# Mixture-of-experts stage: tokens in chunks of 512, 384 and 384 in place of five of 256, down products woven between gate and up products

**Profile.** One profiled execution on the slowest core, in us unless ns is written; L12 is line 12 of the kernel. 1 busy time (PEld: TensorE's weight loads), 2 busy tenths in 40 slices (PEclk: granted clock), 3 DMA queues, 4 the chain that ended last, 5 costly groups with the idle time before them and its releaser, 6 DMA issues. The chain is left out here.

```text
span 2870.4 us, 48365 instructions
## 1 busy us (share of the span) xinstructions
PE 2393.8 (83%) x15726; PEld 1889.4 (66%) x15726; DVE 2202.7 (77%) x3230; ACT 1796.2 (63%) x3358; POOL 1793.9 (62%) x837
## 2 busy tenths in 40 slices
PE   7799989989989989989999976426888898898891
PEld 2466666666666666666666665326888888888891
DVE  0698888888898888888898899567567567567554
ACT  3688878778788788778788886202334334334334
POOL 0787887887787887887888887111443443433424
PEclk9999999999999999999999989657999999999996
DMA  2112112112112111121111121102132132122116
GB/s 65 52 38 67 60 53 67 60 53 67 52 61 67 49 64 61 51 67 51 63 60 59 52 67 52 59 0 67 31 78 56 31 77 58 31 74 60 31 16 242
DMA packets 84421, 170.11 MB, mean 59 GB/s; under 512 B 8480, under 2 KB 52000, under 8 KB 84144
## 3 DMA queue, kind: packets, MB, share of 16 engines
q1 hardware_dynamic: 68784, 145.72, 14.9%
q0 software_dynamic: 15360, 20.98, 4.6%
HBM read 130.49 MB, written 36.18 MB: 58 GB/s over the span
## 5 line engine op out<-in xcount | busy, mean ns | idle before, releaser
L347 POOL TENSOR_TENSOR dbu<-du,b_all 128x2048 f32<-128x2048 f32 x256 | 1161.2, 4542 | 168.5 <-DVE hst L532 168.5
L426 ACT ACTIVATE da<-delta,a_neg 128x512 f32<-128x512 f32 x1024 | 706.0, 691 | 258.8 <-DVE hst L532 252.7
L532 DVE TENSOR_TENSOR_SCAN hst<-da,dbu 128x512 f32<-128x512 f32 x512 | 601.2, 1210 | 133.0 <-ACT da L426 130.6
L532 DVE TENSOR_TENSOR_SCAN hst<-da,carry,dbu 128x512 f32<-128x512 f32 x512 | 631.3, 1269 | 53.8 <-ACT da L426 51.8
L617 PEld LDWEIGHTS w<-ident,hst 128*128 128x128 f32 x2048 | 233.2, 142 | 416.8 <-ACT hTC L414 270.8
L1367 PE MATMUL gu<-x_part,w_part 128*128 128x256 f32 x3840 | 483.1, 285 | 24.3 <-DVE silu L1207 15.4
L1367 PEld LDWEIGHTS gu<-x_part,w_part 128*128 128x128 f32 x3840 | 468.3, 193 | 28.9 <-DVE silu L1207 18.4
L617 PE MATMUL w<-ident,hst 128*128 128x128 f32 x2048 | 325.4, 282 | 193.0 <-ACT hTC L414 166.4
L510 DVE SCALAR_TENSOR_TENSOR yacc<-hd,c_tok,yacc 128x512 f32<-128x512 f32 x512 | 376.2, 735 | 69.5 <-PE hd L617 67.8
L1114 POOL DMA_INDIRECT acc_dram<-eo,token x80 | 129.4, 1617 | 458.2 <-ACT eo L1309 432.2
L555 PE MATMUL gen<-xT,w_u 128*128 128x512 f32 x768 | 395.0, 605 | 14.4 <-DVE w_u L495 12.9
(11 more groups left out here) (183 smaller groups left out, 2851.5 us busy)
## 6 DMA issues: line engine op xcount, KB each, us to landing
b_all<-b_rows SPq DMA_DIRECT2D x128, 512.0 KB, 3.7
xT<-in_xT SPq DMA_DIRECT2D x16, 514.0 KB, 5.1
x_rows<-in_x SPq DMA_DIRECT2D x16, 512.0 KB, 4.9
x_dram<-x SPq DMA_DIRECT2D x16, 512.0 KB, 3.1
acc_dram<-x SPq DMA_DIRECT2D x16, 512.0 KB, 5.3
w_raw<-in_wg SPq DMA_DIRECT2D x8, 1024.0 KB
w_raw<-in_wu SPq DMA_DIRECT2D x8, 1024.0 KB
w_raw<-in_wd SPq DMA_DIRECT2D x8, 1024.0 KB
```

Source lines behind the costliest of these rows:

```text
L347: nc.gpsimd.tensor_tensor(dbu[DBU[n]][:], du[parity][:], b_n, ALU.mult).then_inc(dbu_ready, 1)
L426: nc.scalar.activation(da_bank[t % 2][:], delta[parity][:, t, :], ACT.Exp, scale=a_neg[:, t, n:n + 1]).then_inc(da_ready, 1)
L532: nc.vector.tensor_tensor_scan(hst[DBU[n]][:, t, :], da_bank[t % 2][:], dbu[DBU[n]][:, t, :], initial, ALU.mult, ALU.add).then_inc(scanned, 1)
```

**Old kernel.**

| | before |
|---|---|
| median of 3 runs | 2871.32 us (2870.43 to 2873.97) |
| the profiled execution | 2872.2 us, span 2870.4 us |
| TensorE matmul busy over the span | 2393.8 us (83%) |
| VectorE busy | 2202.7 us (77%) |
| ScalarE, GpSimd busy | 1796.2 us, 1793.9 us |
| mean granted TensorE clock | 0.943 |
| 2250 to 2350 us (experts): TensorE, VectorE busy | 88.02 us, 68.05 us |
| 2250 to 2350 us: granted clock | 0.96 |
| first gate and up product of expert 0 | at 1968.42 us |

**Computes.**

```python
E, K, CF, D, F = 8, 2, 1.25, 256, 1024          # N = 8192 tokens, float32
capacity = max(1, int(CF * N / E))               # 1280
...
disp = jnp.zeros((E, capacity + 1, D), x.dtype).at[se, pos].set(xf[st])
disp = disp[:, :capacity]
g = jnp.einsum('ecd,edf->ecf', disp, wg)
u = jnp.einsum('ecd,edf->ecf', disp, wu)
eo = jnp.einsum('ecf,efd->ecd', jax.nn.silu(g) * u, wd)
gathered = eo[se, jnp.minimum(pos, capacity - 1)]
contrib = gathered * (sw * keep.astype(x.dtype))[:, None]
out = jnp.zeros_like(xf).at[st].add(contrib)
```

**Change tried.** The tile count per chunk becomes 4, 3, 3, so that gate and up matmuls are 512 or 384 wide and there are 24 steps of them per expert in place of 40. Gate and up have a PSUM bank each, two pairs deep. The down matmuls of one hidden block of one chunk (12 or 9 of them) run three steps behind the gate and up step that made their input; they accumulate over the 8 hidden blocks in one set of two banks, and the hidden parts lie in a ring of six. Over the seam between two experts the last three down steps of an expert follow the first gate and up steps of the next. The token units 3 and 4 are transposed and split in steps 1 and 2 of their own expert, and units 0 to 2 in steps 16 to 18 of the expert before. ScalarE's copy of the high weight part writes where GpSimd's low part does, with the same waits.

```diff
-PREPARE_AT, LIST_AT, TR_AT = 4, 19, (30, 32, 34, 36, 39)
-DOWN_PIECE_AT = (4, 5, 6, 7)
-FIRST_TR_AT = (0, 2, 4, 6)
+CHUNK = ((0, 4), (4, 3), (7, 3))
+UNITS = (2, 4, 5)
+WIDE = 4 * P
+LAG, HS = 3, 6
+PREPARE_AT = {1: (0, 1), 2: (2, 3), 3: (4, 5), 4: (6, 7), 5: (8, 9), 7: (10, 11), 9: (12, 13)}
+LIST_AT = {5: (0, 1), 6: (2, 3), 8: (4, 5), 10: (6, 7)}
+READ_LIST_AT = 11
+TURN_AT = {16: 0, 17: 1, 18: 2}
+LATE_TURN_AT = {1: 3, 2: 4}
+FIRST_TURN_AT = {1: 2, 2: 3, 3: 4}
+EVICT_AT = {LAG + FT_ * (j + 1) - NS if j == JC - 1 else LAG + FT_ * (j + 1): j for j in range(JC)}
...
-        hid_part = [[sb(f"hid{b}_part{i}", [P, FT_, SJ * P], F32R) for i in range(2)] for b in range(2)]
+        hid_part = [sb(f"hid_part{i}", [P, HS, WIDE], F32R) for i in range(2)]
-        gu_bank = [ctx.enter_context(nc.psum_tensor(f"gu{i}", [P, 2, SJ * P], F32)) for i in range(4)]
+        gu_bank = [[ctx.enter_context(nc.psum_tensor(f"gu{b}_{i}", [P, WIDE], F32)) for i in range(2)]
+                   for b in range(2)]
...
+            gather(0, 0)
             for e in range(NE):
+                par = e % 2
+                if e > 0:
+                    for p in range(FT_, PIECES):
+                        low_part(e, p)
+                    scatter(e - 1, 1 - par, JC - 1)
+                if e + 1 < NE:
+                    pool.wait_ge(tr_read, (e + 1) * JT)
+                    gather(e + 1, 1 - par)
+                scatter(e, par, 0)
+                for p in range(FT_):
+                    if p == 3:
+                        scatter(e, par, 1)
+                    if e + 1 < NE:
+                        low_part(e + 1, p)
...
+                for n in range(NS):
+                    cols = slice(0, width(n))
+                    dve.wait_ge(silu_ready, e * NS + n + 1)
+                    v.tensor_tensor(silu[n % 4][:, cols], silu[n % 4][:, cols], gu_bank[n % 2][1][:, cols],
                                     ALU.mult).then_inc(product_ready, 1)
                     if n > 0:
+                        low_hidden(e, n - 1, kind)
...
+                    v.tensor_scalar(h_mask[n % 2][:, cols], silu[n % 4][:, cols].bitcast(I32), HIGH_BITS, None,
+                                    ALU.bitwise_and).then_inc(h_masked, 1)
+                    if n < PIECES - FT_ and kind != "mid0":
+                        mask_piece(e, FT_ + n)
+                    if n in late:
+                        split_tokens(e, late[n], False)
+                    if kind == "end":
+                        continue
+                    for i in PREPARE_AT.get(n, ()):
+                        prepare(e + 1, i, False)
+                    if n == READ_LIST_AT:
                         read_lists(e + 1, 1 - par, kind == "mid0")
+                    if n >= NS - FT_:
+                        mask_piece(e + 1, n - (NS - FT_))
+                    if n in TURN_AT:
+                        split_tokens(e + 1, TURN_AT[n], False)
...
+            def gate_up(e, n, kind):
...
+                if kind != "mid0" or n >= 2:
+                    pe.wait_ge(product_ready, e * NS + n - 1)
+                for i in range(2):
+                    products = [(kk, wp, xp) for kk in range(KD) for wp, xp in ((0, 0), (0, 1), (1, 0))]
+                    for m, (kk, wp, xp) in enumerate(products):
+                        last = nc.tensor.matmul(gu_bank[n % 2][i][:, 0:width(n)],
+                                                gu_part[wp][:, i, kk, f * P:(f + 1) * P], x_part[xp][:, kk, tokens_of(j)],
+                                                start=m == 0, stop=m == len(products) - 1)
+                last.then_inc(gu_full, 1)
+
+            def down(e, h):
...
+                pe.wait_ge(hidden_ready, e * NS + h + 1)
+                pe.wait_ge(h_high, e * NS + h + 1)
...
+                if f == 0 and (not isinstance(e, int) or e > 0 or j > 0):
+                    pe.wait_ge(dn_read, e * JC + j)
+                for s in range(CHUNK[j % JC][1]):
+                    for m, (hp, wp) in enumerate(((0, 0), (0, 1), (1, 0))):
+                        last = nc.tensor.matmul(dn_bank[s // SJ][:, s % SJ, :],
+                                                hid_part[hp][:, h % HS, s * P:(s + 1) * P], down_part[wp][:, f, :],
+                                                start=f == 0 and m == 0 and s % SJ == 0, stop=f == FT_ - 1 and m == 2,
+                                                skip_group_check=True)
+                last.then_inc(dn_step, 1)
...
+                for n in range(NS):
+                    gate_up(e, n, kind)
+                    if kind != "mid0" or n >= LAG:
+                        down(e, n - LAG)
+                    if n in late:
+                        turn(e, late[n])
```

More of the change, by code:

```diff
@@ L1014, in experts @@
         x_mask = sb("x_mask", [P, KD, SJ * P], I32)
-        h_mask = [sb(f"h_mask{i}", [P, SJ * P], I32) for i in range(2)]
+        h_mask = [sb(f"h_mask{i}", [P, WIDE], I32) for i in range(2)]
         hot_low = sb("hot_low", [P, TILES, P], BF16)
@@ L1024, in experts @@
         x_part = [sb(f"x_part{i}", [P, KD, CAP], F32R) for i in range(2)]
-        silu = [sb(f"silu{i}", [P, SJ * P]) for i in range(4)]
-        hid_part = [[sb(f"hid{b}_part{i}", [P, FT_, SJ * P], F32R) for i in range(2)] for b in range(2)]
+        silu = [sb(f"silu{i}", [P, WIDE]) for i in range(4)]
+        hid_part = [sb(f"hid_part{i}", [P, HS, WIDE], F32R) for i in range(2)]
         eo = sb("eo", [P, ST, DM])
-        gu_bank = [ctx.enter_context(nc.psum_tensor(f"gu{i}", [P, 2, SJ * P], F32)) for i in range(4)]
+        gu_bank = [[ctx.enter_context(nc.psum_tensor(f"gu{b}_{i}", [P, WIDE], F32)) for i in range(2)]
+                   for b in range(2)]
         dn_bank = [ctx.enter_context(nc.psum_tensor(f"dn{i}", [P, SJ, DM], F32)) for i in range(2)]
@@ L1042, in experts @@
         share_ready = sem("share_ready")
-        gathered = [sem(f"gathered{j}") for j in range(JC)]
+        gathered = [sem(f"gathered{j}") for j in range(JT)]
         tr_full = sem("tr_full")
@@ L1049, in experts, with width, tokens_of @@
         hidden_ready = sem("hidden_ready")
-        dn_full = sem("dn_full")
+        dn_step = sem("dn_step")
         dn_read = sem("dn_read")
         added = sem("added")
-        GU, QT = JC * FT_, TILES // 8
         x1_d, acc_d = dram["x1"], dram["acc"]
+        def width(n):
+            return CHUNK[n // FT_ % JC][1] * P
+        def tokens_of(j):
+            return slice(CHUNK[j][0] * P, (CHUNK[j][0] + CHUNK[j][1]) * P)
         def over_experts(eng, emit):
@@ L1079, in _, with low_part @@
         def _(pool):
[L1080 to L1089, removed]
+            def low_part(e, p):
+                pool.wait_ge(w_masked, e * PIECES + p + 1)
+                if p < FT_:
+                    pool.wait_ge(gu_full, e * NS - FT_ + p + 1)
+                else:
+                    pool.wait_ge(dn_step, e * NS - FT_ + 2 * (p - FT_) + 2)
+                raw, parts = raw_piece(w, p)
+                nc.gpsimd.tensor_tensor(parts[1], raw, mask_of(w, p, F32), ALU.subtract).then_inc(w_low, 1)
             def gather(e_next, par):
@@ L1097, in gather @@
                         bounds_check=TOK - 1).then_inc(gathered[s // SJ], 16)
[L1099 to L1121, removed]
@@ L1124, in _, with scatter @@
-            expert(-1, 1, "start")
-            for e in range(NE):
-                expert(e, e % 2, "mid0" if e == 0 else "end" if e == NE - 1 else "mid")
+            def scatter(e, par, j):
+                pool.wait_ge(dn_read, e * JC + j + 1)
+                if j == 0 and e > 0:
+                    pool.wait_ge(added, e * (ST * 16))
+                for s in range(CHUNK[j][0], CHUNK[j][0] + CHUNK[j][1]):
+                    nc.gpsimd.indirect_dma_start(
+                        out=acc_d, out_offset=bass.IndirectOffsetOnAxis(ap=token[par][:, s:s + 1], axis=0),
+                        in_=eo[:, s, :], in_offset=None, bounds_check=TOK - 1,
+                        compute_op=ALU.add).then_inc(added, 16)
@@ L1176, in mask_piece, with split_tokens, low_hidden @@
                                 ).then_inc(w_masked, 1)
[L1178 to L1184, removed]
+            def split_tokens(e, u, first):
+                dve.wait_ge(tr_full, e * JT + u + 1)
+                if not first:
+                    dve.wait_ge(x_high, e * JT + u)
+                    dve.wait_ge(tr_read, e * JT + u)
+                v.tensor_scalar(x_mask[:], tr_bank[u % 2][:].bitcast(I32), HIGH_BITS, None, ALU.bitwise_and
                                 ).then_inc(x_masked, 1)
-                dve.wait_ge(x_masked, e * JC + j + 1)
-                v.tensor_tensor(x_part[1][:, :, j * SJ * P:(j + 1) * SJ * P], tr_bank[j % 2][:],
+                dve.wait_ge(x_masked, e * JT + u + 1)
+                v.tensor_tensor(x_part[1][:, :, u * SJ * P:(u + 1) * SJ * P], tr_bank[u % 2][:],
                                 x_mask[:].bitcast(F32), ALU.subtract).then_inc(tr_read, 1)
```

(230 more changed lines are left out.)

26 lines of the change are left out of this document (10 added, 16 removed).

**Outcome.** The kernel now needs 2.7% less time.

The changed kernel takes 2793.17 us (median of four runs, 2790.38 to 2798.26) against 2870.88 us for the kernel before in the same comparison: ratio 0.973, 95% interval 0.9718 to 0.9741, 78 us less. The forecast was 2793 us; its terms were not all of the right size or cause.

What follows compares the result with a forecast made beforehand. TensorE was taken to bound the experts. Gains of 60 + 10 + 15 less 12 us gave 73 us, with the clock 78 us: 2793 us predicted, range 2755 to 2840.

Steps and rivals of the forecast that it cites:

- 12 us lost: Costs set against the gains: 10 us for VectorE's crowded first steps and 2 us for a longer start.
- The seam between experts: TensorE's waits and slow matmuls between experts: 9.8 us, seven times, 69 us; new order and down products remove 60 us.
- Waits for VectorE's products: TensorE waiting for VectorE's product, 12.2 us over 4.63 experts; half should go, 10 us gained.
- Wider matmuls: Some 0.010 us overhead per gate and up matmul; 192 fewer an expert give 1.9 us, 15 us in all.
- Crowded first steps: VectorE's steps 1 and 2, 5.7 us against TensorE's 4.4 us, may bring back 1 to 2 us an expert, 10 us.
- The single set of down banks: Down products lack a second buffer, so each chunk's eviction must fit under one gate and up step; no size given.
- The start: Two token units come first, so the longer start costs 2 us.
- A clock that stays up: TensorE's clock staying up adds a little more gain, taking the sum from 73 us to 78 us.
- The way to the other side: VectorE's low hidden part doubles from 0.612 us: 24 us an expert added against 18 saved, 2920 us; slower 0.07.

**Why the prediction was right, and where it was not.**

The forecast of 2793 us (2755 to 2840) met the measured 2793.17 us. That TensorE bounds the experts, that the seam is the largest term and that waits for VectorE go was right; that the sum met to 0.2 us is luck. Its terms were 60 us for the seam, 10 us for other waits for VectorE, 15 us for the width, 12 us lost and 5 us for the clock. The traces show 39 us of seam waits, 28 us of the other waits, nothing for the width on TensorE, 13 us lost (start, end and evictions) and 21 us less busy time.

The main cause of the gain is that TensorE no longer waits for VectorE: such waits, with those for weights at the seam, were 68.9 us over the experts (31.7, 15.4, 13.0, 7.1 and 1.7), and are 1.1 us. There are two reasons for it. First, GpSimd now splits three weight pieces of the next expert before it waits for a scatter. With this order alone put into the old kernel it took 2830.29 us against 2866.94, 36.7 us less; with it alone taken out of the new kernel 2814.94 us against 2793.17, 22 us more. It is worth less in the new kernel because the woven products absorb a part of the same stall. Second, the down products are woven between the gate and up steps, so that TensorE needs a product every 2.11 us, and VectorE takes 2.01 us for one even with list work. With the same 256-wide chunks and the three pieces ahead of the scatter in both, weaving (with the last token unit moved behind the next expert's first steps, and two more moves in GpSimd's queue) took 2798.58 us against 2830.29, 31.7 us less. The width of the chunks is worth what is left, 5 to 8 us.

- **The seam between experts, forecast at 60 us.** That it was the largest term and would go was right. Its size failed: one seam was read (4.45 us for a transpose, 3.79 us for weights, 1.6 us of slow matmuls) and taken seven times, but the 3.79 us wait occurred twice in the whole stage (7.1 us in all, which the forecast's own rows showed for 4.63 experts). The waits of the seam were 38.8 us and not 58, and the order that removes them gives 36.7 us in the old kernel. Its cause failed in part: the forecast credited the moved token units and the woven products, and did not see GpSimd's queue. With the scatter put back ahead of the pieces, what it credited still took the stall from 38.8 us to 19.7 us; the rest is the order. VectorE's 10.11 us wait for GpSimd, and GpSimd's 14.41 us wait for a scatter, stood in the trace one step further back, and with the three pieces moved the old tiling, with its old token units and its blocks, loses 31.5 of the 31.7 us of transpose wait.
- **Waits for VectorE's products, forecast at 10 us.** Under-sized. The estimate halved a row of the gate and up products and left out the down products' wait for the low hidden part. The two were 15.4 and 13.0 us over the stage, and 0.4 us are left, so 28 us went. In the woven kernel of 256 columns a step lasts 2.11 us in place of a bare 1.40 us, and VectorE's step with a piece of list work 2.01 us.
- **Wider matmuls, forecast at 15 us for TensorE.** This step failed: it took 0.117 us at 256 columns as 0.107 us of columns plus a fixed 0.010 us. A matmul of 512 columns takes 0.233 us and one of 384 about 0.175 us, so the time is proportional, 0.455 ns a column, and TensorE gained nothing. The Trainium skill, page "TensorE: Matmul & The Clock Gate", section "Back-to-back issue gap", gives an isolated gap of N / 2.4 + 2.5 ns for the warm clock, so 109 ns and 216 ns here, and a sustained 131 ns for 512 columns in a stream of weight loads and matmuls. The trace of such a stream differs from both, with 117 and 233 ns for these float32r operands, and the measurement decides. What the width does give is fewer instructions: VectorE is busy 2140.4 us with wide chunks and 2180.9 us with narrow woven ones.
- **Crowded first steps, forecast at 10 us lost.** They are crowded, but TensorE waits only 0.4 us for products in the whole stage. Steps ran 3.9 to 4.7 us there, and 5.7 us where an eviction was waited for; two PSUM pairs with a lag of three steps were enough. The single set of down banks, named and not priced, cost 7.9 us in place of it: seven eviction waits of about 1.1 us.
- **The start, forecast at 2 us lost.** The first gate and up product came at 1971.12 us and not 1968.42 us, 2.7 us. Not foreseen was the end: from the last down product to the load of the final norm's rows it is 14.7 us where it was 12.3 us, with three tiles to evict and scatter in place of two.
- **A clock that stays up, forecast as "a little more" (5 us).** It was the larger effect: TensorE's busy time fell by 20.9 us with the same columns, some 17 us of it by the clock (an estimate: half of the 68 us that it was busy at the lower level before, less half of the 34 us after). In the kernel with the scatter put back, 12 matmuls of 384 columns behind a wait of 2.75 us take 3.92 us at a granted clock of 0.57, and 2.24 us elsewhere, at 1.00.
- **The way to the other side** (VectorE's low hidden part doubling) did not come: it took 0.698 us at 512 columns, 0.612 us at 256 before.

What was not settled: weaving was tried together with the late transpose and two moves in GpSimd's queue (late weight pieces and gathers ahead of scatters), so the 31.7 us belong to all of them together, though the waits that went, 33.5 us, were all for VectorE's products. Undone alone in the new kernel, weaving cost 62 us, but with side work placed for even steps.

**What to carry to other kernels.**

When TensorE waits for VectorE, read what VectorE waited for before it, and go on to the first engine that stands in front of one item of its in-order queue with ready work behind it: letting three pieces of ready work ahead of that item was worth 36.7 us here. Weave two kinds of matmuls when one of them alone outruns the engine that feeds it. Count how often a wait occurs before multiplying it, and do not call the difference between a matmul's time and its column count a fixed cost without a second width to check it.

**What the runs showed of the hardware.**

Engines that have no part in it stand late in a run of indirect gathers. In the kernels before and after, and in three of the four others, once an expert from late in GpSimd's ten gather issues on, TensorE starts matmuls singly or a few at a time with 0.2 to 1.1 us between them, and ScalarE stands still. In the new kernel with the down products in blocks it shows in most experts as one wait of 2.4 to 5.0 us. In the kernel after:

```profile
2223.53 1.01 POOL L1110 DMA_INDIRECT xg<-x_dram,token  x1 [0.30 <-issue]
2224.84 1.01 POOL L1110 DMA_INDIRECT xg<-x_dram,token  x1 [0.30 <-issue]
...
2227.26 1.00 PE L1388 MATMUL dn<-w_part,hid_part 128*128 128x256 f32 x5 [0.64 <-issue]
...
2228.70 0.38 PE L1388 MATMUL dn<-w_part,hid_part 128*128 128x256 f32 x1 [0.45 <-issue]
2228.74 0.49 ACT L1309 ACTIVATE silu<-gu 128x384 f32<-128x384 f32 x1 [7.66 <-remote]
```

Here the stretch from 2223.26 to 2234.46 us took 11.2 us for work that takes 5.6 us elsewhere in the expert, with a granted clock of 0.64 at its end (2232 to 2235 us). It recurs seven times, so it is worth some 40 us in all (an estimate, 7 times 5.6), the largest loss left. TensorE's waits with no releaser, most of which stand here, were 21.5 us before and are 21.6 us now, so it has next to no part in the gain. Its cause was not tried: the gathers' issue, their transfers, and the loading of instructions, which the profile shows on DMA queues as well, are all open.

Some VectorE operations stretch when GpSimd computes beside them: a weight mask of 0.42 us took 2.62 us (2277.42 to 2280.04) while GpSimd split three pieces (2275.47 to 2279.75), and the low hidden part of 0.42 us took 1.38 us. The Trainium skill, page "SBUF — State Buffer", section "Who interferes with whom", says that a VectorE instruction with two SBUF inputs contends with a GpSimd instruction that reads SBUF; the trace agrees for the low hidden part.

Matmul time of float32r operands was proportional to columns from 256 to 512, at 0.455 ns a column with a granted clock of 1.00, where one column a cycle at 2.4 GHz would be 0.417 ns.
